# Two zero fills moved into the linear attention, and a later place for the second half's transposes in an eight-expert layer

**Profiler page.** The page is one execution under the profiler, slowest core; times in us unless marked ns, Lnnn a source line. Parts: engine busy times, 40 slices in busy tenths (PEclk is TensorE's granted clock), DMA queues, the critical chain, the costliest instruction groups (busy, mean ns, idle before and its releaser), DMA issues.

```text
span 907.5 us, 14256 instructions
## 1 busy us (share of the span) xinstructions
PE 674.5 (74%) x4580; PEld 347.8 (38%) x4580; DVE 575.6 (63%) x1110; ACT 446.9 (49%) x853; POOL 330.8 (36%) x767
## 2 busy tenths in 40 slices
PE   4082777627327947499999999999999999930993
PEld 4071322516217944113333434343333423330893
DVE  5426599843732447597788787879987895060343
ACT  2051601204105635027777677867767678910661
POOL 0615166163552421622332324143432444206242
PEclk9997989759558986559999999999999999965897
DMA  8963400025213011650020202020020000001203
GB/s 252 198 168 82 194 0 1 0 71 157 39 41 80 29 56 58 177 112 1 2 53 2 54 2 55 1 55 1 14 42 1 2 2 1 2 0 55 76 28 99
DMA packets 56857, 51.31 MB, mean 57 GB/s; under 512 B 6080, under 2 KB 46732, under 8 KB 56528
## 3 DMA queue, kind: packets, MB, share of 16 engines
q1 hardware_dynamic: 52096, 42.19, 18.4%
q0 software_dynamic: 4544, 7.60, 3.3%
q10 hardware_dynamic: 144, 0.61, 0.2%
HBM read 30.04 MB, written 21.80 MB: 57 GB/s over the span
## 4 chain that ended last, share of the span: by engine, by line
PE 52%; DVE 21%; issue 8%; DMA 7%; POOL 5%; ACT 5%; SPq 0%; POOLq 0%; ACTq 0%; DVEq 0%
PE PS L982 13%; PE PS L924 11%; PE PS L949 11%; DVE ARENA L1599 5%; PE PS L762 5%; PE PS L773 5%; DVE XN L1209 2%; POOL ARENA L1652 2%; POOL slots_x L1661 2%; DVE ARENA L1558 2%; DVE PS L1549 2%; DMA ARENA<-slots_x 2%; DVE STATS L1182 1%; ACT ARENA L1148 1%; PE PS L709 1%
## 5 line engine op out<-in xcount | busy, mean ns | idle before, releaser
L1599 DVE TENSOR_REDUCE ARENA<-PS 128x1 f32<-128x1024 f32 x256 | 300.9, 1219 | 65.6 <-PE PS L924 64.9
L1148 ACT ACTIVATE ARENA<-PS 128x512 f32<-128x512 f32 x512 | 272.8, 610 | 73.0 <-PE PS L949 67.8
L924 PE MATMUL PS<-ARENA 72*128 72x512 bf16 x512 | 164.6, 405 | 17.7 <-DMA ARENA<-k_parts 11.4
L949 PE MATMUL PS<-ARENA 75*128 75x512 bf16 x512 | 162.4, 384 | 0.0
L982 PE MATMUL PS<-ARENA 128*8 128x128 f32 (+8 forms) x1920 | 151.3, 430 | 1.0 <-POOL ARENA L1751 0.6
L1751 POOL TENSOR_SCALAR_AFFINE_SELECT ARENA<-ARENA 128x128 f32<-128x128 f32 x256 | 74.3, 295 | 144.0 <-ACT ARENA L1148 143.7
L1516 DVE TENSOR_TENSOR ARENA<-PS,ARENA 128x512 f32<-128x512 f32 x46 | 31.8, 692 | 82.7 <-PE PS L762 82.7
L949 PEld LDWEIGHTS PS<-ARENA 75*128 75x128 bf16 x512 | 47.5, 97 | 91.4 <-ACT ARENA L1148 41.1
L924 PEld LDWEIGHTS PS<-ARENA 72*128 72x128 bf16 x512 | 42.6, 99 | 102.4 <-DVE ARENA L1599 38.9
L709 PE MATMUL PS<-C,ARENA 128*128 128x128 f32 x110 | 22.0, 344 | 80.3 <-DMA ARENA<-slots_x 80.3
L647 PE MATMUL PS<-C,XN 128*128 128x128 f32 x96 | 23.4, 395 | 70.4 <-DVE XN L1209 69.1
(11 more groups left out here) (166 smaller groups left out, 853.1 us busy)
## 6 DMA issues: line engine op xcount, KB each, us to landing
ARENA<-q_parts SPq DMA_DIRECT2D x24, 192.0 KB
ARENA<-k_parts SPq DMA_DIRECT2D x24, 192.0 KB
ARENA<-pack_dram SPq DMA_DIRECT2D x8, 514.0 KB, 6.8
ARENA<-slots_x SPq DMA_DIRECT2D x16, 256.0 KB, 3.9
slots_y<-ARENA SPq DMA_DIRECT2D x32, 128.0 KB, 2.4
slots_x<-FILL SPq DMA_DIRECT2D x2, 1483.5 KB, 23.5
ARENA<-slots_x SPq DMA_DIRECT2D x10, 258.0 KB, 4.1
k_parts<-ARENA SPq DMA_DIRECT2D x10, 256.0 KB, 3.4
```

The source lines that it names most:

```text
L924: ins = nc.tensor.matmul(PS[:, slot + c, :], Q3[0:KQ, G % Q3R, g, i * P:(i + 1) * P], K3[0:KQ, G % Q3R, g, c * 512:(c + 1) * 512], start=T ...
L949: nc.tensor.matmul(PS[:, bank, 0:w], K3[0:MR + 3, G % Q3R, i, j * P:(j + 1) * P], Q3[0:MR + 3, G % Q3R, i, half * 512:half * 512 + w], sta ...
L1148: nc.scalar.activation(PT[:, n % NPT, 0:w], PS[:, bank_of[x], 0:w], ACT.Exp).then_inc(b_exp, 1)
L1599: nc.vector.tensor_reduce(NM[:, k % 4, i:i + 1], PS[:, slot:slot + 2, :].rearrange("p b n -> p (b n)"), AX.X, ALU.max, negate=True).then_i ...
```

**Timings so far.**

- median of 3 runs: 909.74 us (909.63 to 914.75)
- profiled execution, its own time: 909.32 us
- its span in the trace: 907.5 us
- granted TensorE clock, mean: 0.869
- first ffn0 layer, GpSimd's first scatter to last gather: 25.3 to 85 us
- second ffn0 layer, the same: 186 to 240 us
- fills of the ffn1 tables: 2 x 1483.5 KB, 23.5 us from issue to landing (median)
- weights of ffn1: 8 x 514 KB, issued from 88.23 us, 6.8 us to landing (median)
- last part of the parameters: 1536 KB, 12.5 us to landing

**Task.**

```python
def _L0_ffn_ref(inputs, Wr, br, W1, b1, W2, b2):
    ...
    probs = jax.nn.softmax(x @ Wr + br, axis=-1)
    gate = jnp.max(probs, axis=-1, keepdims=True)
    idx = jnp.argmax(probs, axis=-1)
    mask = jax.nn.one_hot(idx, E, dtype=jnp.float32)
    pos = (jnp.cumsum(mask, axis=0) * mask).astype(jnp.int32)
    mask = mask * (pos < C).astype(jnp.float32)
    ...
    dispatch = combine
    expert_in = jnp.einsum('nd,nec->ecd', x, dispatch)
    h = jax.nn.relu(jnp.einsum('ecd,edf->ecf', expert_in, W1) + b1[:, None, :])
    eo = jnp.einsum('ecf,efd->ecd', h, W2) + b2[:, None, :]
    out = jnp.einsum('ecd,nec->nd', eo, combine)
    return out.reshape(B, T, D)

x = L0_attn_x
x = x + 0.5 * _L0_ffn_ref(_layernorm(x, axis=-1), ...)
x = x + _L0_attn_ref(_layernorm(x, axis=-1), ...)
x = x + 0.5 * _L0_ffn_ref(_layernorm(x, axis=-1), ...)
x = x + 0.5 * _L1_ffn_ref(_layernorm(x, axis=-1), ...)
x = x + _L1_attn_ref(_layernorm(x, axis=-1), ...)
x = x + 0.5 * _L1_ffn_ref(_layernorm(x, axis=-1), ...)
```

**Change tried.** The fills of the two ffn1 tables leave the start of the kernel. One is issued before the loads of the ffn1 weights, and the other after them, all on SyncE's queue, when the first ffn0 layer's tokens have been updated. And the transposes of chunks 4 to 7 are put elsewhere in TensorE's order, with their copies in ScalarE's: chunk 4 from before `up(4)` to before `up(7)`, chunk 5 from `up(6)` to `up(8)`, chunk 6 from `up(8)` to `up(10)`, chunk 7 from `up(10)` to `up(12)`. This holds for both ffn0 layers.

```diff
+NEXT_CHUNK = {0: 2, 2: 3, 7: 4, 8: 5, 10: 6, 12: 7}
...
             sp.dma_start(C[:, EARLY:FFN0], params[:, EARLY:FFN0]).then_inc(ffn0_loaded, 16)
-            for k in (2, 3):
+            sp.dma_start(C[:, FFN0:NCOL], params[:, FFN0:NCOL]).then_inc(rest_loaded, 16)
+
+            def fill_slots(k):
+
                 sp.dma_start(sx_rows[k], FILL[:, :].unsqueeze(1).to_broadcast([P, NT, P + 1])).then_inc(slots_filled[k], 16)
-            sp.dma_start(C[:, FFN0:NCOL], params[:, FFN0:NCOL]).then_inc(rest_loaded, 16)
+
             def load_experts():
 
                 sp.wait_ge(x_updated, T)
+                fill_slots(2)
                 for e in range(E):
                     sp.dma_start(WT[:, e * WB:(e + 1) * WB], f1_pack[e]).then_inc(w_loaded, 16)
                 sp.dma_start(B2[:, :], f1_b2[:, :]).then_inc(w_loaded, 16)
+                fill_slots(3)
...
                     for n in range(2 * E):
-                        if n % 2 == 0 and n // 2 + 2 < len(chunks):
-                            if n // 2 + 2 == 4:
-
-                                down(n - 1)
-                            turn(n // 2 + 2)
+                        if n in NEXT_CHUNK:
+                            turn(NEXT_CHUNK[n])
                         up(n)
-                        if n >= 1 and n != 4:
+                        if n >= 1:
                             down(n - 1)
...
                     for n in range(2 * E):
-                        if n % 2 == 0 and n // 2 + 2 < len(chunks):
-                            copy_turned(n // 2 + 2)
+                        if n in NEXT_CHUNK:
+                            copy_turned(NEXT_CHUNK[n])
```

**Predicted.** Both ffn0 layers were taken as chains of latencies, with the start of the gathers setting the gain. The terms 7.9 + 0.6 + 2.5 = 11.0 us gave a forecast of 898.9 us, between 896 and 904 us.

**Effect.** The kernel now needs 1.0% less time.

| kernel | median (runs) | before, on the same chip | ratio, 95% interval |
|---|---|---|---|
| the change | 902.94 us (898.97 to 904.18) | 910.50 us | 0.9900 (0.9856 to 0.9945) |
| the change, a second time | 900.68 us (898.99 to 907.90) | 911.29 us | 0.9891 (0.9869 to 0.9914) |
| the change, a third time | 900.62 us (898.82 to 902.89) | 910.63 us | 0.9886 (0.9825 to 0.9946) |

The change makes the kernel about 1% faster, 9 to 10 us (0.0100 to 0.0114 times 911). The first profile of the changed kernel took 902.72 us, with a span of 901.0 us and a granted clock of 0.864.

A forecast was written before the change was run, and what follows sets the result against it.

The forecast's parts named there:

- a sum of 11.0 us: Both ffn0 layers: 7.9 us and 0.6 us in the first plus 2.5 us in the second.
- the first layer would look like the second: First ffn0 layer, eighth scatter to TensorE's first transpose: without the fills, about 7.9 us earlier.
- The new order of the transposes: Second ffn0 layer: the gathers that start at 219.49 us come 2.5 us earlier.
- counted the wait as gone: Second ffn0 layer: TensorE does three first-half experts during its 1.16 us wait for chunk 4.
- a restart behind the wait: Second ffn0 layer, TensorE behind the wait for chunk 4: some 0.7 us, an estimate, within the 2.5 us.
- The term that was mis-sized: First ffn0 layer: 7.9 us from moving the fills and 0.6 us from the new order.
- 0.6 us for the order: First ffn0 layer: the new order gains 0.6 us, as chunk 4 will be waited for once scatters are undisturbed.
- The fills cost nothing that shows in the linear attention: Linear attention: two landings of 23.5 us fit in the queue, idle from about 115 to 186 us.
- The way to a slower end: Fills and weights still hold the queue at the second layer's table loads, or slow linear attention: about 914 us; chance 0.03.

**Why the prediction was right.**

The prediction was 898.9 us, within 896 to 904 us, from a sum of 11.0 us; the three medians of the change are 902.94, 900.68 and 900.62 us, 7.6 to 10.6 us below the kernel before measured beside them, with ratios of 0.9886 to 0.9900.

**The main cause: the two 1.5 MB fills were in flight under the first layer's scatters, and are no longer.** (The eighth scatter completes the first half's table, and the first transpose waits for it.) The prediction argued that without them the first layer would look like the second: 5 us instead of 12.9 us from the eighth scatter to the first transpose, a gain of 7.9 us. Measured: 5.10 to 5.17 us in three profiles of the change, and 5.12 us with the fills alone moved. That kernel had its first gathers at 58.76 us, where the kernel before had them at 64.87 and 64.36 us. That the fills are enough for it, without the parameters that stood behind them in the queue, was shown by putting the parameters ahead and leaving the fills at the start: the chain of waits still spent 7.92 us in the scatters' DMA, where it is 2.17 us after the change and 9.25 us before. The parameters had a share, which the prediction didn't name: with the new order of the transposes, putting them ahead of the fills brought the first gather from 64.12 to 62.06 us, and moving the fills away brought it to 57.15 us.

**The new order of the transposes** was put at 2.5 us in the second layer. Over all profiles the eighth scatter to the first gather takes 25.6 us on average with the old order (three profiles, 24.4 to 26.4 us) and 23.1 us with the new (five, 22.3 to 23.7 us): 2.6 us. The size was right, but partly by luck. The prediction started from the profile with the shortest old-order time (24.41 us, a wait of 1.16 us for chunk 4), and from there the new order's average is only 1.3 us earlier; the other two profiles with the old order waited 2.57 and 2.97 us. And one step behind the size was wrong: the prediction counted the wait as gone, since three experts of the first half would fill it. TensorE still waits in each of the five profiles with the new order, 0.50 and 1.08 us for chunk 4 in two of them and 0.29 to 1.25 us for chunk 5 in three. The gain comes because little of the first half is left behind the wait: the last expert, where four stood before. The 0.7 us that the prediction added for a restart behind the wait is measured by no run here. The transposes of chunk 5 still stand ahead of the first half's last product, `down(7)`; putting them behind it was not tried.

**The term that was mis-sized** is the first layer's: 7.9 us for the fills plus 0.6 us for the order, 8.5 us at the gathers. Measured 7.5 us (64.6 us on average of the two profiles before, 57.15 us over three of the change). Part of the difference is the profile that was read: from the eighth scatter to the first transpose it shows 12.88 us, a second profile of the same kernel 11.91 us, and from their average the change gains 7.3 us. The rest is the order's 0.6 us, which didn't come on top: from the first transpose to the first gather it takes 17.4 to 17.6 us both before and after the change. The order only makes good what the earlier start would cost. With the fills alone moved, TensorE is ready too early and waits 0.51 us for the second chunk and 0.72 us for chunk 4; that stretch takes 19.2 us, and about 5.9 us of gain reach the gathers. With the new order on top chunk 4 isn't waited for in this layer, and the gathers come 1.6 us earlier still (58.76 to 57.15 us); where the fills stay the order gives 0.5 us (64.6 to 64.12 us). Adding the measured terms, 7.5 + 2.6 = 10.1 us, agrees with the ratios (9.1 to 10.4 us). The forecast itself is 0.2 us above what its sum gives (909.74 - 11.0 = 898.7 us).

**The fills cost nothing that shows in the linear attention**, as predicted. The DMA share there is 1.01 from 92 to 112 us, but between the layers the kernels with the fills in this place took 110.9 us on average, the others 110.4 us, while single profiles of either kind differ by up to 2.2 us. A cost of some tenths of a microsecond can't be told from that.

**The way to a slower end** that the prediction named, a queue still full when the second layer's tables are loaded, didn't come about: from 112 to 122 us the DMA engines are idle (share 0.00), and the second layer's scatters begin only at 177 us.

**What to carry to other kernels.**

Look at what lies in a shared DMA queue's time, not only at what waits for it: a bulk fill that nobody needs for 200 us can still set the pace of small transfers that everybody waits for, and its place is a stage whose engines take nothing from memory. When a stage is a chain of latencies, price the removal of one link up to the point that sets the end, since the next link's wait takes its share at once (here, with the fills alone moved, 7.8 us at the first transpose became 6.1 us at the first gather). When a late input is asked for in the middle of a list of independent work, put the request as late as the consumers behind it allow; the gain is the work that no longer stands behind it, even if the wait itself remains.

**What was not expected of the hardware.**

- The same kernel took 898.8 to 907.9 us over its runs, and two of its profiles differ by 9.1 us (897.1 and 906.2 us of span). The difference sits in few places: 1.9 us between the two ffn0 layers (110.01 and 111.88 us), 1.4 us in the second layer (22.31 and 23.74 us), and 5.0 us in the softmax attention (473.6 and 478.6 us), where a wait of 4.41 us before the first masked scores was followed by a later rise of the granted clock (mean 0.50 for 0.68 over the same 10 us of the stage). Why these scores wait in some runs was not tried, and the trace names nothing that released them; they follow a stretch in which the DMA engines were 60 to 73% busy.
- The store that releases the gathers of the second layer landed in 1.8 us with the old order and in 2.4 to 3.1 us with the new. With the new order its predecessors come closer together; that this is the reason is argued, not shown. The order alone isn't enough for it: in the first layer, with the fills at the start, the store landed in 1.8 us with the new order too.
